# One-hot operands at an eight-byte pitch, fewer count columns, and an earlier slot stage in a four-layer graph network

## Chip, core and metric

The kernel runs on one NeuronCore of a Trainium2 chip. The metric is the device time of one execution in microseconds (us). Engine names are those of the profile: PE (TensorE matmul), PEld (its weight loads), DVE (VectorE), ACT (ScalarE), POOL (GpSimd), SP (SyncE, which here only issues transfers).

## The reference, cut to what matters

A graph of 6250 nodes with 64 features and 200000 edges, sorted by destination, goes through four layers. What the change touches are the sums over edges that the first layer normalises by, the number of edges that arrive at each node, and the message passing of the last layer:

```python
in_deg  = jnp.maximum(segment_sum(counts, dst, N), 1.0)    # counts = edge_weight, layer 0
out_deg = jnp.maximum(segment_sum(counts, src, N), 1.0)
w = counts * keep * rsqrt(out_deg[src] * in_deg[dst])
...
cnt = segment_sum(ones(E), dst, N)                         # layer 1, mean over arriving edges
...
msg = x[src] * edge_weight1                                # layer 3, three rounds
agg = segment_sum(msg, dst, N)
```

## The kernel before, in words

Edges are padded to 200704 and lie on the 128 partitions in 1568 columns. Node n is the pair (low 7 bits, n >> 7), so node sums live in a 128 x 49 table (`P` x `NT`). The program is a row of stages, each a block in which every engine has its own instruction list; a stage ends when all its engines have ended, and `clear` then resets the semaphores.

**`prepare` (L178)** is the first stage. SP loads the edge columns and then writes zeros over the accumulators and the `spread` buffer and copies `attr_g` (loop L249). DVE splits source and destination into low and high parts (`lo`, `hi`), cuts the edge weight into three bf16 parts (`parts`, L307 to L313), and then loops (L318): 49 iterations of two steps, 98 steps of `ST` = 16 edge columns. One step makes for both ends w (0 source, 1 destination) a one-hot of the high part (`hot[w][k][:, 0]`, 49 x 16, L323), a one-hot of the low part (`oh`, 128 x 16, L327), and three weighted copies of the former (`hot[w][k][:, 1:4]`, L332). PE (L402, L404) then adds, for each of the 16 edge columns t, a product of one-hots into PSUM: `out_bins` gets 3 x 49 weighted columns by source, `in_bins` 4 x 49 by destination (the unweighted count and three weighted parts). The edge column is the innermost index of every one-hot, so that the elements that PE reads for one t lie 16 bf16 elements, 32 bytes, apart:

```python
pe.matmul(out_bins, oh[0][k][:, :, t], hot[0][k][:, 1:1 + PARTS, :, t], ...)   # L402
mm = pe.matmul(in_bins, oh[1][k][:, :, t], hot[1][k][:, :, :, t], ...)         # L404
```

The one-hots are double-buffered by k; DVE waits on `binned` (L321) until PE has finished the step before last, PE waits on `oh_made`. After the loop DVE, PE and ACT work out counts, degrees and the first edge of each node (`first_idx`, L337 to L388).

**`graph_layers` (L2515)** runs layers 0 to 2 (stages `nodes0` to `nodes3`). It uses `rs_in`, `rs_out` (the roots of the degrees), the counts, and the first and last edge of each node.

**`take_slots` (L2172)** runs after it. POOL fetches for each node its first `CAP` = 64 edges as records of two words (source, `edge_weight1`) in 49 indirect transfers of 512 bytes a row (L2192); DVE then splits them into `fields` (L2205 to L2225), reading a word at every eight bytes. **`scatter_rows` (L2229)** turns the fields into dense blocks. Its DVE loop (L2322 to L2331) makes one-hots in groups of `UQ` = 4 edges, so that PE (L2277) reads moving and stationary operands at an eight-byte pitch. **`dense_layers`** and `finish` end the program. Behind `nc.If(falls > 0)` stands a general path that the given input does not take.

Of the kernel before, what the change touches and what calls it, by code (L numbers as in the profile page):

```python
# [56 lines left out]
CAP = 64  # L57
LASTN = NODES - (NT - 1) * P
# [13 lines left out]
def bcast(ap, shape):  # L72

    return ap.to_broadcast(shape)
# [12 lines left out]
class Core:  # L87


    def __init__(self, nc, ctx):  # L90
# [21 lines left out]
        self.unsorted = sb("unsorted", [1, 1], I32)  # L112
        self.trash = sb("trash", [P, 1])
# [64 lines left out]
def prepare(c, x_in, src_cols, dst_cols, ew_cols, ew1_cols, dst_seq, dst_prev, src_rows, attr_g):  # L178
# [1981 lines left out]
class Slots:  # L2160

    def __init__(self, c, ctx):

        def sb(name, shape, dt):
            return ctx.enter_context(c.nc.sbuf_tensor("slots_" + name, shape, dt))

        self.fields = sb("fields", [P, FIELDS, NTP, CAP], BF16)
        self.ident = sb("ident", [P, P], BF16)
        self.values = sb("values", [P, P, UQ], BF16)


def take_slots(c, slots, recs):  # L2172

    nc = c.nc
    ctx, sb, sem, sems = stage(c, "take_slots")
    fields = slots.fields
    with ctx:
        rec = sb("rec", [P, NT, 2 * CAP], I32)
        part = sb("part", [P, NT, CAP], I32)
        left = sb("left", [P, NT, CAP])  # L2180
        col_i = sb("col_i", [P, P], I32)
        slot = sb("slot", [P, CAP])
        made, step = sem("made"), sem("step")
        weight = rec[:, :, :].bitcast(F32).rearrange("p n (s k) -> p n s k", k=2)[:, :, :, 1]
        node = rec[:, :, :].rearrange("p n (s k) -> p n s k", k=2)[:, :, :, 0]
        block = ctx.enter_context(nc.Block())

        @block.gpsimd
        def _(g):
            g.iota(col_i[:, :], pattern=[[1, P]], base=0, channel_multiplier=0).then_inc(made, 1)  # L2190
            for t in range(NT):
                g.indirect_dma_start(rec[:, t, :], None, recs[:, :],  # L2192
                                     bass.IndirectOffsetOnAxis(ap=c.first_idx[:, t:t + 1], axis=0))\
                    .then_inc(c.gathered[0], 16)

        @block.vector
        def _(v):
            v.wait_ge(made, 1)
            v.tensor_copy(slots.values[:, :, :], bcast(col_i[:, :].unsqueeze(2), [P, P, UQ])).then_inc(step, 1)
            v.tensor_copy(slot[:, :], col_i[:, 0:CAP]).then_inc(step, 1)  # L2200
            v.tensor_copy(slots.ident[:, :], c.ident[:, :]).then_inc(step, 1)
            v.memset(fields[:, :, NT:NTP, :], 0.0).then_inc(step, 1)
            v.wait_ge(c.gathered[0], 16 * NT)
            v.wait_ge(step, 4)
            v.tensor_scalar(part[:, :, :], node, P - 1, None, ALU.bitwise_and).then_inc(step, 1)  # L2205
            v.wait_ge(step, 5)
            v.tensor_copy(fields[:, 0, 0:NT, :], part[:, :, :]).then_inc(step, 1)
            v.wait_ge(step, 6)
            v.tensor_scalar(part[:, :, :], node, 7, None, ALU.logical_shift_right).then_inc(step, 1)
            v.wait_ge(step, 7)  # L2210
            v.tensor_copy(fields[:, 1, 0:NT:2, :], part[:, 0:NT:2, :]).then_inc(step, 1)
            v.tensor_scalar(fields[:, 1, 1:NT:2, :], part[:, 1:NT:2, :], float(NT), None, ALU.add)\
                .then_inc(step, 1)
            v.tensor_tensor(left[:, :, :], bcast(slot[:, :].unsqueeze(1), [P, NT, CAP]),
                            bcast(c.cnt[:, :].unsqueeze(2), [P, NT, CAP]), ALU.is_lt).then_inc(step, 1)
            v.wait_ge(step, 10)
            v.tensor_tensor(left[:, :, :], left[:, :, :], weight, ALU.mult).then_inc(step, 1)
            v.wait_ge(step, 11)
            v.tensor_copy(fields[:, 2, 0:NT, :], left[:, :, :]).then_inc(step, 1)
            for j in range(PARTS - 1):  # L2220
                v.wait_ge(step, 12 + 2 * j)
                v.tensor_tensor(left[:, :, :], left[:, :, :], fields[:, 2 + j, 0:NT, :], ALU.subtract)\
                    .then_inc(step, 1)
                v.wait_ge(step, 13 + 2 * j)
                v.tensor_copy(fields[:, 3 + j, 0:NT, :], left[:, :, :]).then_inc(step, 1)  # L2225
    clear(c, sems)


# [297 lines left out]
def build(nc, ins, out):  # L2526

    with ExitStack() as ctx:
# [4 lines left out]
        prepare(c, *first)  # L2533
        graph_layers(c, ins, w0, w1, w2)
        with ExitStack() as held:
            slots = Slots(c, held)
            take_slots(c, slots, ins["recs"])
            scatter_rows(c, slots)
# [3 lines left out]
        finish(c, out)  # L2542
        with nc.If(falls > 0):
            c.round = "general_"
            prepare(c, *first)
            sort_edges(c, ins["dst_cols"], ins["dst_seq"], ins["attr_rows"])
            lay_out_sorted(c)
            graph_layers(c, ins, w0, w1, w2)
# [56 lines left out]
```

## Time and profile before

| what | value |
|---|---|
| median of 3 runs | 13373.33 us (13370.53 to 13383.13) |
| profiled execution, its own time | 13375.18 us |
| its span (first to last instruction) | 13373.6 us |
| PE busy over the span | 8188.5 us (61%) |
| DVE busy | 6205.7 us (46%) |
| POOL busy | 7541.9 us (56%) |
| DMA, mean | 134 GB/s |

A row of instructions names the source line, the engine, the operation and its output and inputs. "Idle before" is the time for which that engine stood still just before the instruction, with what ended it. Matmul durations include the time through the array, so that neighbours overlap: the pace of PE is read from starts. Shares over the whole span mix stages with different limits; the first stage, up to about 1045 us, is read by itself.

### The profile page before, as it was taken

The numbers are of one execution on the slowest core, as the hardware profiler recorded it, in microseconds if no ns is written. First come the engines' busy times: TensorE is split into PE (matmuls) and PEld (weight loads), VectorE is DVE, ScalarE is ACT, GpSimd is POOL, SyncE is SP. The second block draws the span as 40 slices with busy tenths as digits, with TensorE's granted clock in tenths as the row PEclk, the third lists the DMA queues.
The fourth block names the chain that finished last, engine by engine and source line by source line (L and its number), as shares of the span: only waits on it lengthen the run. The fifth ranks groups of instructions, "written<-read, shape, count | busy, mean of one in ns | idle before, by whom it ended". The sixth has DMA issues, their size and how long they took to land. (4 is left out here: it accounts for less than half of the span.)

```text
span 13373.6 us, 137456 instructions
## 1 busy us (share of the span) xinstructions
PE 8188.5 (61%) x39920; PEld 5186.2 (39%) x39920; DVE 6205.7 (46%) x9292; ACT 2046.2 (15%) x3450; POOL 7541.9 (56%) x6600
## 2 busy tenths in 40 slices
PE   8994444444344434443678888566666628887887
PEld 4443333333333333332444444333333317774333
DVE  5554555555555555554222222255565548883000
ACT  0000000000000000000111111122222215552000
POOL 0005888888888888887477777477777750000000
PEclk9999999999999999999798988677777759989998
DMA  9003555555555555554244444255555523337998
GB/s 405 22 0 76 91 91 92 91 92 89 92 91 91 90 90 93 91 92 76 74 106 105 105 104 106 50 144 146 147 148 146 147 64 140 140 143 308 406 405 358
DMA packets 1774960, 1787.82 MB, mean 134 GB/s; under 512 B 972712, under 2 KB 1591051, under 8 KB 1741419
## 3 DMA queue, kind: packets, MB, share of 16 engines
q1 hardware_dynamic: 781178, 1257.70, 28.0%
q0 software_dynamic: 386880, 374.80, 16.7%
q10 hardware_dynamic: 606816, 154.16, 5.1%
q8 instruction: 57, 0.93, 0.0%
q14 instruction: 29, 0.23, 0.0%
HBM read 1290.69 MB, written 521.85 MB: 136 GB/s over the span
## 5 line engine op out<-in xcount | busy, mean ns | idle before, releaser
L879 POOL DMA_INDIRECT acc<-edges_to_acc,edges_acc_idx x1576 | 2495.3, 1583 | 486.0 <-issue 480.2
L1035 PE MATMUL psQ<-ident,edges_v_s 128*64 128x128 f32 x1568 | 405.4, 414 | 2826.8 <-issue 2826.8
L893 POOL DMA_INDIRECT edges_rows<-node_table,edges_idx x1568 | 1636.6, 1044 | 481.0 <-issue 450.8
L1743 POOL DMA_INDIRECT edges_rows<-node_table,edges_idx x1568 | 1627.3, 1038 | 492.0 <-issue 470.5
L1345 POOL DMA_INDIRECT edges_rows<-node_table,edges_idx x1568 | 1479.5, 944 | 603.0 <-issue 467.4
L1035 PEld LDWEIGHTS psQ<-ident,edges_v_s 128*64 128x64 f32 x1568 | 210.4, 158 | 3000.7 <-issue 2972.2
L1364 DVE TENSOR_TENSOR_SCAN edges_scn<-edges_flg,edges_scn,psP 64x512 f32<-64x512 bf16 x392 | 498.5, 1272 | 1462.4 <-PE psP L1401 1462.4
L2277 PE MATMUL psP<-scatter_hot_w,scatter_oh 128*128 128x98 bf16 x9600 | 914.2, 272 | 216.3 <-DVE scatter_hot_w L2331 216.3
L953 DVE TENSOR_TENSOR edges_act_in<-edges_rows,psP 128x256 f32<-128x256 f32 x392 | 165.2, 421 | 1847.3 <-DMA edges_rows<-node_table,edges_idx 1847.3
L2423 PE MATMUL psP<-dense_chunk,h 128*64 128x448 f32 x2058 | 849.6, 568 | 202.3 <-DMA dense_chunk<-at 200.8
L2277 PEld LDWEIGHTS psP<-scatter_hot_w,scatter_oh 128*128 128x128 bf16 x9600 | 867.3, 118 | 261.5 <-issue 251.3
L1064 ACT COPY edges_to_acc<-psP 128x256 f32<-128x256 f32 x392 | 145.9, 372 | 4799.6 <-PE psP L1042 4117.8
L404 PE MATMUL psQ<-prepare_hot,prepare_oh 128*128 128x196 bf16 x1568 | 850.4, 542 | 0.0
L2425 PE MATMUL psP<-dense_chunk,h 128*64 128x448 f32 x2058 | 849.7, 568 | 0.0
L402 PE MATMUL psQ<-prepare_hot,prepare_oh 128*128 128x147 bf16 x1568 | 713.4, 455 | 38.2 <-DVE prepare_hot L332 38.2
L1042 PEld LDWEIGHTS psP<-edges_v_d,edges_same 128*128 128x128 f32 x3136 | 717.2, 334 | 14.5
L1776 DVE TENSOR_TENSOR_SCAN edges_scn<-edges_flg,edges_scn,edges_msg 64x512 f32<-64x512 bf16 x392 | 500.5, 1277 | 467.5 <-ACT edges_msg L1859 467.5
L1042 PE MATMUL psP<-edges_v_d,edges_same 128*128 128x64 f32 x3136 | 708.6, 408 | 0.0
L2302 ACT COPY scatter_stag<-psP 128x784 f32<-128x784 f32 x400 | 632.1, 1580 | 491.7 <-PE psP L2277 491.7
L1807 PE MATMUL psP<-ident,edges_rows 128*128 128x128 f32 x1568 | 352.8, 366 | 539.5 <-DMA edges_rows<-node_table,edges_idx 539.2
L2394 POOL MEMSET dense_hidden<- 1x896 f32 x2 | 1.6, 837 | 1180.3 <-POOLq L145 1180.3
L995 DVE TENSOR_TENSOR_SCAN edges_scn<-edges_flg,edges_scn,psQ 64x512 f32<-64x512 bf16 x392 | 498.6, 1272 | 329.1 <-PE psQ L1035 329.1
(275 smaller groups left out, 14658.0 us busy)
## 6 DMA issues: line engine op xcount, KB each, us to landing
dense_chunk<-at SPq DMA_DIRECT2D x147, 3136.0 KB, 24.3
edges_drow<-spread SPq DMA_DIRECT2D x784, 256.0 KB, 4.3
at<-scatter_stag SPq DMA_DIRECT2D x100, 1568.0 KB, 8.2
scans<-edges_outr ACTq DMA_DIRECT2D x294, 512.0 KB, 6.5
spread<-prepare_zeros SPq DMA_DIRECT2D x98, 1024.0 KB, 17.0
edges_srow<-src_rows SPq DMA_DIRECT2D x392, 256.0 KB, 3.6
edges_flg<-flags SPq DMA_DIRECT2D x784, 128.0 KB, 3.7
edges_rows<-node_table,edges_idx POOLq DMA_INDIRECT x4704
```

What stands on the lines that cost most here:

```text
L402: pe.matmul(out_bins, oh[0][k][:, :, t], hot[0][k][:, 1:1 + PARTS, :, t], start=False, stop=False, skip_group_check=True)
L404: mm = pe.matmul(in_bins, oh[1][k][:, :, t], hot[1][k][:, :, :, t], start=False, stop=False, skip_group_check=True)
L879: g.indirect_dma_start(c.acc[t][:, :], bass.IndirectOffsetOnAxis(ap=acc_idx[r][:, t:t + 1], axis=0), to_acc[r][:, t, :], None, compute_op= ...
L893: g.indirect_dma_start(rows[u][:, t, :], None, c.table[:, :], bass.IndirectOffsetOnAxis(ap=idx[k][:, col:col + 1], axis=0))\
L1035: mm = pe.transpose(ps_t[r][:, t * P:(t + 1) * P], v_s[r][:, t, :], c.ident[:, :])
L1042: mm = pe.matmul(ps_m[:, t * F:(t + 1) * F], same[r][:, t, :], v_d[r][:, t, :], start=True, stop=True)
L1345: g.indirect_dma_start(rows[u][:, t, :], None, c.table[:, :], bass.IndirectOffsetOnAxis(ap=idx[k][:, col:col + 1], axis=0))\
L1743: g.indirect_dma_start(rows[u][:, t, :], None, c.table[:, :], bass.IndirectOffsetOnAxis(ap=idx[k][:, col:col + 1], axis=0))\
L2277: mm = pe.matmul(ps_rows[r][:, t, 0:2 * NT], oh[u % 2][:, q, :, e], hot_w[u % 2][:, p, q, :, e], start=(p == 0), stop=(p == PARTS - 1))
L2302: a.copy(stag[half][:, :, :, t0:t0 + STEP].rearrange("p b n t -> p t b n"), ps_rows[h][:, :, 0:2 * NT].rearrange("p t (b n) -> p t b n", b ...
L2423: pe.matmul(ps_sum[n % 2][0], c.h[:, s, :], chunk[m % RING][:, 0:NB, q, :], start=(s == 0), stop=False, skip_group_check=True)
L2425: mm = pe.matmul(ps_sum[n % 2][1], c.h[:, s, :], chunk[m % RING][:, NB:2 * NB, q, :], start=(s == 0), stop=False, skip_group_check=True)
```

## The change

The stage `prepare` gets one-hots in groups of four edges, like those of `scatter_rows`: the tile is `[P, TQ, NT, UQ]` with `TQ` = 4 groups of `UQ` = 4 edges, and the elements that PE reads for one edge lie 4 bf16 elements, eight bytes, apart. The destination side keeps only its unweighted one-hot: `in_bins` has 49 columns in place of 196, and the weighted copies are made for the source side alone, in three instructions. The weighted in-degree is summed on DVE in `take_slots` from the fetched records instead; these have three words now (`RW` = 3: source, `edge_weight1`, `edge_weight`), 768 bytes a row, read at every twelve bytes. `take_slots` moves from behind `graph_layers` to right behind `prepare`, and takes over the work on counts, degrees and first edges. The tiles that it shares (`Slots`) are allocated before `prepare`. The old `prepare` remains as `prepare_general` for the general path. The core of the diff, `prepare` first:

```diff
-        oh = [[sb(f"oh{w}{k}", [P, P, ST], BF16) for k in range(2)] for w in range(2)]
-        hot = [[sb(f"hot{w}{k}", [P, 1 + PARTS, NT, ST], BF16) for k in range(2)] for w in range(2)]
+        oh = [[sb(f"oh{w}{k}", [P, TQ, P, UQ], BF16) for k in range(2)] for w in range(2)]
+        hot = [[sb(f"hot{w}{k}", [P, (1 + PARTS, 1)[w], TQ, NT, UQ], BF16) for k in range(2)] for w in range(2)]
...
+                    n = i * 2 + k
+                    def of(a):
+                        return a[:, bass.ds(n * ST, ST)].rearrange("p (q e) -> p q e", e=UQ).unsqueeze(2)
+                    v.wait_ge(binned, n - 1 + LEAD)
+                    for w in range(2):
+                        v.tensor_tensor(hot[w][k][:, 0, :, :, :],
+                                        bcast(slots.values[:, 0:NT, :].unsqueeze(1), [P, TQ, NT, UQ]),
+                                        bcast(of(hi[w]), [P, TQ, NT, UQ]), ALU.is_equal).then_inc(oh_made, 1)
+                    for w in range(2):
+                        v.tensor_tensor(oh[w][k][:, :, :, :],
+                                        bcast(slots.values[:, :, :].unsqueeze(1), [P, TQ, P, UQ]),
+                                        bcast(of(lo[w]), [P, TQ, P, UQ]), ALU.is_equal).then_inc(oh_made, 1)
+                    v.wait_ge(oh_made, n * 7 + 1 + LEAD)
+                    for p in range(PARTS):
+                        v.tensor_tensor(hot[0][k][:, 1 + p, :, :, :], hot[0][k][:, 0, :, :, :],
+                                        bcast(of(parts[:, p, :]), [P, TQ, NT, UQ]), ALU.mult).then_inc(oh_made, 1)
...
+                    pe.wait_ge(oh_made, (i * 2 + k) * 7 + 7 + LEAD)
+                    for t in range(ST):
+                        q, e = t // UQ, t % UQ
+                        pe.matmul(out_bins, oh[0][k][:, q, :, e], hot[0][k][:, 1:1 + PARTS, q, :, e],
+                                  start=False, stop=False, skip_group_check=True)
+                        mm = pe.matmul(in_bins, oh[1][k][:, q, :, e], hot[1][k][:, 0, q, :, e],
+                                       start=False, stop=False, skip_group_check=True)
+                    mm.then_inc(binned, 1)
```

Then `take_slots`, of which the gather and the new sum stand here, and the order of the stages:

```diff
+            g.memset(ones[:, :], 1.0).then_inc(made, 1)
+            g.wait_ge(placed, 1)
+            for t in range(NT):
+                g.indirect_dma_start(rec[:, t, :], None, recs[:, :],
+                                     bass.IndirectOffsetOnAxis(ap=c.first_idx[:, t:t + 1], axis=0))\
+                    .then_inc(c.gathered[0], 16)
...
+            v.tensor_copy(c.first_idx[:, :], c.first[:, :]).then_inc(placed, 1)
...
+            v.tensor_tensor(slot_m[:, :, :], bcast(slot[:, :].unsqueeze(1), [P, NT, CAP]),
+                            bcast(c.cnt[:, :].unsqueeze(2), [P, NT, CAP]), ALU.is_lt).then_inc(step, 1)
...
+            v.wait_ge(c.gathered[0], 16 * NT)
...
+            v.tensor_tensor(slot_w[:, :, :], weight, slot_m[:, :, :], ALU.mult).then_inc(step, 1)
+            v.wait_ge(step, 17)
+            v.tensor_reduce(deg[:, 0, :], slot_w[:, :, :], AX, ALU.add).then_inc(step, 1)
...
-        prepare(c, *first)
-        graph_layers(c, ins, w0, w1, w2)
         with ExitStack() as held:
             slots = Slots(c, held)
+            prepare(c, slots, ins["x"], ins["src_cols"], ins["dst_cols"], ins["ew_cols"],
+                    ins["dst_seq"], ins["dst_prev"], ins["src_rows"], ins["attr_g"])
             take_slots(c, slots, ins["recs"])
+            graph_layers(c, ins, w0, w1, w2)
             scatter_rows(c, slots)
```

What this moves shows in the order of the instructions. On DVE, one step of the loop in `prepare` (of its second `hot` on; REGISTER_ALU and ISA rows set registers or wait; numbers behind a name are partitions and elements). Before:

```order
L323 TENSOR_TENSOR prepare_hot<-prepare_columns,prepare_hi 128x784
L327 REGISTER_ALU
L327 TENSOR_TENSOR prepare_oh<-prepare_columns,prepare_lo 128x2048
L327 REGISTER_ALU
L327 TENSOR_TENSOR prepare_oh<-prepare_columns,prepare_lo 128x2048
L331 ISA
L332 REGISTER_ALU
L332 TENSOR_TENSOR prepare_hot<-prepare_hot,prepare_parts 128x2352
L331 REGISTER_ALU
L332 TENSOR_TENSOR prepare_hot<-prepare_hot,prepare_parts 128x2352
```

The same piece of the changed kernel:

```order
L314 TENSOR_TENSOR prepare_hot<-slots_values,prepare_hi 128x784
L318 REGISTER_ALU
L318 TENSOR_TENSOR prepare_oh<-slots_values,prepare_lo 128x2048
L318 REGISTER_ALU
L318 TENSOR_TENSOR prepare_oh<-slots_values,prepare_lo 128x2048
L321 ISA
L323 REGISTER_ALU
L323 TENSOR_TENSOR prepare_hot<-prepare_hot,prepare_parts 128x784
L323 ISA
L323 TENSOR_TENSOR prepare_hot<-prepare_hot,prepare_parts 128x784
L323 ISA
L323 TENSOR_TENSOR prepare_hot<-prepare_hot,prepare_parts 128x784
```

Two products of 2352 elements became three of 784; the four comparisons kept their sizes.

On POOL, from the end of `prepare` to the first instruction of `nodes0` (`nodes_turned_sb`). Before:

```order
L271 AFFINE_SELECT after<-after 128x128
L181 UNCONDITIONAL_BRANCH
L151 UNCONDITIONAL_BRANCH
L155 ISA
L145 UNCONDITIONAL_BRANCH
L726 UNCONDITIONAL_BRANCH
L728 MEMSET nodes_turned_sb 1x896
```

In the changed kernel:

```order
L265 AFFINE_SELECT after<-after 128x128
L197 UNCONDITIONAL_BRANCH
L153 UNCONDITIONAL_BRANCH
L157 ISA
L147 UNCONDITIONAL_BRANCH
L382 UNCONDITIONAL_BRANCH
L384 MEMSET take_slots_ones 128x128
L387 DMA take_slots_rec<-in_recs,first_idx 128x192 x49
L354 UNCONDITIONAL_BRANCH
L153 UNCONDITIONAL_BRANCH
L157 ISA
L147 UNCONDITIONAL_BRANCH
```

The 49 indirect transfers stand between the two stages now, with rows of 192 words (128 before), and one more stage boundary.

On DVE, the end of `take_slots` and the start of `scatter_rows` before:

```order
L2222 TENSOR_TENSOR take_slots_left<-take_slots_left,slots_fields 128x3136
L2225 CAST slots_fields<-take_slots_left 128x3136
L2177 UNCONDITIONAL_BRANCH
L2308 UNCONDITIONAL_BRANCH
L2249 UNCONDITIONAL_BRANCH
L2249 ISA
L2321 ISA
L2322 TENSOR_TENSOR scatter_oh<-slots_values,scatter_turn 128x2048
```

In the changed kernel the layer norm at the end of `nodes3` stands there:

```order
L963 RECIPROCAL nodes_ln_rstd<-nodes_ln_root 128x49
L965 SCALAR_TENSOR_TENSOR h<-h,nodes_ln_rstd 128x3136
L2186 UNCONDITIONAL_BRANCH
L2550 UNCONDITIONAL_BRANCH
L2491 UNCONDITIONAL_BRANCH
L2491 ISA
L2563 ISA
L2564 TENSOR_TENSOR scatter_oh<-slots_values,scatter_turn 128x2048
```

Nothing stands between `nodes3` and `scatter_rows` any more.

## Rows read from the trace of the kernel before

**Rows 1.** The page's head and its first part: busy time of each engine.
```profile
span 13373.6 us, 137456 instructions
PE 8188.5 (61%) x39920; PEld 5186.2 (39%) x39920; DVE 6205.7 (46%) x9292; ACT 2046.2 (15%) x3450; POOL 7541.9 (56%) x6600
```

**Rows 2.** Groups by line, first stage: count | busy us, mean ns | idle before.
```profile
L404 PE MATMUL psQ<-prepare_hot,prepare_oh 128*128 128x196 bf16 x1568 | 850.4, 542 | 0.0
L402 PEld LDWEIGHTS psQ<-prepare_hot,prepare_oh 128*128 128x128 bf16 x1568 | 232.6, 148 | 234.8 <-DVE prepare_hot L332 38.7
L323 DVE TENSOR_TENSOR prepare_hot<-prepare_columns,prepare_hi 128x784 bf16<-128x784 bf16 x196 | 102.3, 563 | 408.1 <-PE psQ L404 407.6 <-DVE prepare_parts L313 0.5
```

**Rows 3.** Timeline of PE in the steady loop: start us, duration us, engine, line.
```profile
1000.16 0.45 PE L402 MATMUL psQ<-prepare_hot,prepare_oh 128*128 128x147 bf16 x1
1000.43 0.55 PE L404 MATMUL psQ<-prepare_hot,prepare_oh 128*128 128x196 bf16 x1
1000.80 0.45 PE L402 MATMUL psQ<-prepare_hot,prepare_oh 128*128 128x147 bf16 x1
```

**Rows 4.** Timeline: DVE's first step, and the last matmul of the loop.
```profile
36.88 1.04 DVE L323 TENSOR_TENSOR prepare_hot<-prepare_columns,prepare_hi 128x784 bf16<-128x784 bf16 x2 [0.48 <-DVE prepare_parts L313]
37.84 2.35 DVE L327 TENSOR_TENSOR prepare_oh<-prepare_columns,prepare_lo 128x2048 bf16<-128x2048 bf16 x2
40.12 2.67 DVE L332 TENSOR_TENSOR prepare_hot<-prepare_hot,prepare_parts 128x2352 bf16<-128x2352 bf16 x2
42.70 1.04 DVE L323 TENSOR_TENSOR prepare_hot<-prepare_columns,prepare_hi 128x784 bf16<-128x784 bf16 x2
...
1036.57 0.54 PE L404 MATMUL psQ<-prepare_hot,prepare_oh 128*128 128x196 bf16 x1
```

**Rows 5.** Windows in the first stage: length, PE, PEld, DVE, ACT, POOL, granted clock, DMA share, GB/s.
```profile
350.00:355.00 5.00, 5.00 (x17) 2.38 (x16) 3.42 (x3) 0.00 (x0) 0.00 (x0) 1.00 0.19 80
```

**Rows 6.** Timeline of scatter_rows, where operands lie eight bytes apart.
```profile
11209.61 4.57 PE L2277 MATMUL psP<-scatter_hot_w,scatter_oh 128*128 128x98 bf16 x48 [0.24 <-DVE scatter_hot_w L2331]
...
11211.56 2.75 DVE L2331 TENSOR_TENSOR scatter_hot_w<-scatter_hot,scatter_turn 128x1568 bf16<-128x1568 bf16 x3
...
11214.23 1.22 DVE L2322 TENSOR_TENSOR scatter_oh<-slots_values,scatter_turn 128x2048 bf16<-128x2048 bf16 x1
...
11214.45 4.58 PE L2277 MATMUL psP<-scatter_hot_w,scatter_oh 128*128 128x98 bf16 x48 [0.26 <-DVE scatter_hot_w L2331]
```

**Rows 7.** Windows of PE there: length, busy, granted clock, DMA share, GB/s.
```profile
11209.00:11210.00 1.00, 0.76 (x10) 0.50 0.00 0
11211.00:11212.00 1.00, 1.00 (x14) 1.00 0.00 0
```

**Rows 8.** Timeline: the end of prepare and the first DVE instruction of nodes0.
```profile
1041.60 0.19 DVE L370 CAST first_idx<-first 128x49 int32<-128x49 f32 x1
...
1045.48 0.11 DVE L740 MEMSET nodes_w<- 1x64 f32 x1 [1.60 <-PEq L145]
```

**Rows 9.** Timeline of take_slots: its first instruction, its gather, its DVE passes, the next stage.
```profile
10924.48 0.23 POOL L2190 IOTA take_slots_col_i<- 128x128 int32 x1 [33.50 <-ACTq L2177]
...
10925.17 0.95 POOL L2192 DMA_INDIRECT take_slots_rec<-in_recs,first_idx  x1 [0.46 <-issue]
...
10987.70 1.79 DVE L2205 TENSOR_SCALAR take_slots_part<-take_slots_rec 128x3136 int32<-128x3136 int32 x1 [62.10 <-DMA take_slots_rec<-in_recs,first_idx]
...
10998.44 3.42 DVE L2217 TENSOR_TENSOR take_slots_left<-take_slots_left,take_slots_rec 128x3136 f32<-128x3136 f32 x1
...
11015.76 0.61 PEld L2263 LDWEIGHTS psQ<-slots_ident,slots_fields 128*128 x5 [192.90 <-issue]
```

**Rows 10.** Groups by line, whole span: indirect transfers on POOL, and the scan on DVE.
```profile
L879 POOL DMA_INDIRECT acc<-edges_to_acc,edges_acc_idx x1576 | 2495.3, 1583 | 486.0 <-issue 480.2 <-DMA acc<-edges_to_acc,edges_acc_idx 5.8
L2192 POOL DMA_INDIRECT take_slots_rec<-in_recs,first_idx x49 | 46.2, 944 | 15.1 <-issue 15.1
L995 DVE TENSOR_TENSOR_SCAN edges_scn<-edges_flg,edges_scn,psQ 64x512 f32<-64x512 bf16 x392 | 498.6, 1272 | 329.1 <-PE psQ L1035 329.1
```

More of the change, by code:

```diff
@@ L57 @@
 CAP = 64
+RW = 3
 LASTN = NODES - (NT - 1) * P
@@ L112, in __init__ @@
         self.unsorted = sb("unsorted", [1, 1], I32)
+        self.fall_sum = sb("fall_sum", [P, 1])
         self.trash = sb("trash", [P, 1])
@@ L172, in stage, with __init__, sb @@
     return ctx, sb, sem, sems
-def prepare(c, x_in, src_cols, dst_cols, ew_cols, ew1_cols, dst_seq, dst_prev, src_rows, attr_g):
+class Slots:
+    def __init__(self, c, ctx):
+        def sb(name, shape, dt):
+            return ctx.enter_context(c.nc.sbuf_tensor("slots_" + name, shape, dt))
+        self.fields = sb("fields", [P, FIELDS, NTP, CAP], BF16)
+        self.ident = sb("ident", [P, P], BF16)
+        self.values = sb("values", [P, P, UQ], BF16)
+        self.number = sb("number", [P, CAP], F32)
@@ L179, in prepare, with prepare_general @@
+def prepare_general(c, x_in, src_cols, dst_cols, ew_cols, ew1_cols, dst_seq, dst_prev, src_rows, attr_g):
     nc = c.nc
@@ L2157, in layer_nodes @@
     clear(c, sems)
[L2160 to L2226, printed above, removed]
@@ L2544, in build @@
             c.round = "general_"
-            prepare(c, *first)
+            prepare_general(c, *first)
             sort_edges(c, ins["dst_cols"], ins["dst_seq"], ins["attr_rows"])
@@ L2577, in arrays @@
     ew1 = padded(a.pop("edge_weight1")[:, 0], 0)
-    recs = np.zeros((EP + CAP, 2), np.int32)
+    recs = np.zeros((EP + CAP, RW), np.int32)
     recs[:EP, 0] = src
+    ew = padded(a.pop("edge_weight"), 0)
     recs[:EP, 1] = ew1.view(np.int32)
+    recs[:EP, 2] = ew.view(np.int32)
     prev = np.full(EP, -1, dst.dtype)
@@ L2585, in arrays @@
         dst_seq=dst.reshape(P, EC), dst_prev=prev.reshape(P, EC),
-        ew_cols=cols(padded(a.pop("edge_weight"), 0)),
+        ew_cols=cols(ew),
         ew1_cols=cols(ew1), recs=recs,
```

232 lines of the change are left out of this document (added).

## The prediction

> **What bounds the kernel now.** I read the page's head first: PE is busy 61% of 13373.6 us, POOL 56%, DVE 46% [rows 1]. No engine fills the span, so the stages have to be read one by one, and only two are touched in their work: the first one, and the slot stage.
>
> In the first stage the groups by line come next. DVE's first comparison of a step stands idle 408.1 us, and 407.6 of them end with PE's last matmul of an earlier step [rows 2]; PE shows no idle time before L404. So PE sets the pace. The timeline gives that pace: the 147-column matmul keeps the next one waiting 0.27 us, the 196-column one 0.37 us [rows 3]. From DVE's second step at 42.70 to the end of the last matmul, 1036.57 + 0.54 = 1037.11, there are 1568 pairs: 994.4 / 1568 = 0.634 us a pair, or 1.85 ns for each of the 343 moving columns. The weight loads (148 ns [rows 2]) don't show in it, since both times go with the columns alone. The loop in all, from DVE's first instruction at 36.88 [rows 4], takes 1000.2 us.
>
> DVE by itself would need 5.82 us a step (36.88 to 42.70 [rows 4]), PE 16 x 0.634 = 10.1. The transfers that SP issues beside the loop are nearly over by 355 us: their share falls to 0.19 in that window [rows 5]. So nothing but PE holds the stage after that.
>
> **The new step on PE.** A pair has 147 + 49 = 196 columns in place of 343, and they lie 8 bytes apart in place of 32. The trace has that pitch in `scatter_rows`: 48 matmuls of 98 columns take 4.57 us, 95 ns each, 0.97 ns a column, weight loads included [rows 6]. From below, a pair takes 196 x 0.97 = 190 ns. From above, the 49-column matmul can be no cheaper than those of 98 columns, because its weight load is as long: 143 + 95 = 238 ns. Sixteen pairs make 3.0 to 3.8 us; I take 3.8. The first burst there began at a granted clock of 0.50 and took 4.57 us, a later one at full clock 4.58 [rows 6, 7]: a lower clock doesn't lengthen such a burst.
>
> **The new step on DVE.** Two comparisons of 784 take 0.96 us and two of 2048 take 2.28, from start to start [rows 4]. The products go from two of 2352 elements to three of 784. One of 2352 takes (42.70 - 40.12) / 2 = 1.29, one of 1568 in groups of four takes (11214.23 - 11211.56) / 3 = 0.89 [rows 4, 6]; 0.40 less for 784 fewer, so one of 784 takes 0.49. The step is 0.96 + 2.28 + 1.47 = 4.71 us. PE's 3.8 lie beside the next step, so DVE sets the pace. If that cover went, they would come on top (a rival below). The wait on `binned` then ends before DVE comes to it.
>
> 98 x 4.71 + 3.8 for PE's last step = 465.4 us against 1000.2: **-534.8**. Turning back at the loop's end costs DVE between nothing and the 0.3 us by which POOL's transfers follow each other without a cause (15.1 / 49 [rows 10]), 49 times: 0 to 15 us. I take 0, since DVE's idle time in the old loop is put down to PE almost whole. SP's transfers end at some 355 us, before DVE's new end at about 500, and cost nothing; PE's and DVE's work under them goes on as after them.
>
> **The moved stage.** Before, 8.4 us lay between the last matmul (1037.11) and `nodes0` (1045.48 [rows 8]). Now there come one more stage boundary, 1.6 (the idle time before that instruction), and the way to `first_idx`, 1041.79 - 1037.11 = 4.7, with less queued in front of it. POOL waits for that, and 49 transfers wait behind POOL. Their gather takes 10987.70 - 10925.17 = 62.5, and the way from there to the next stage 28.1 [rows 9]. In that way the mask leaves for the time under the gather and the product with `edge_weight` takes its place, one pass for another; the sum over 64 slots is new, 3.4 by the pass of equal size [rows 9], and small operations on 49 or 98 columns add some 1.0. The root on ACT runs beside the passes that follow. Sum 1.6 + 4.7 + 62.5 + 28.1 + 4.4 = 101.3: **+92.9**. Counts, end indices and the mask lie under the gather and cost nothing.
>
> Where the stage stood, 10924.48 to 11015.76 goes [rows 9]: **-91.3**; `scatter_rows` begins at the boundary where it began.
>
> Two sizes are not in the trace. Rows of 768 bytes: from below 944 ns a transfer, as for 512; from above 1583, as for the accumulating one [rows 10], 49 x 0.64 = 31 us. I take 944, because POOL writes as many descriptors as before and no wait on a transfer shows there. Reads at twelve bytes, four passes: from below no loss, because the pass that reads every eight bytes takes 3.42 us for 3136 elements, 1.09 ns each; from above the scan's 1272 / 512 = 2.48 ns an element [rows 9, 10], which adds 2 x 6.0 + 2 x 4.4 = 21 us. I take **+3**, near the lower end, as the step from eight to twelve bytes is small.
>
> **Sum.** -534.8 + 92.9 - 91.3 + 3 = -530.2. The profiled execution took 13375.2 us (span 13373.6 and 1.6 around it), 1.9 above the median of the runs: 13375.2 - 530.2 - 1.9 = **12843 us**. The graph layers and the dense layers keep their instructions and cost what they did.
>
> **Rivals.**
>
> A: *PE stays the bound.* If a column costs 1.85 ns whatever the pitch, a step takes 16 x 196 x 1.85 = 5.80 us: 98 x 1.09 more, and 2.0 at the end, 12952. The 0.97 ns of the eight-byte matmuls speak against it [rows 6]; for it only that those stand in another stage. Chance 0.04. The Trainium skill ("SBUF — State Buffer", section on the DMA port swizzle) says that SBUF is read in lines of 16 bytes and that full bandwidth needs at least two hits in each; eight bytes is that limit. By it A would be out and PE would run a column a cycle, 82 ns a pair at 2.4 GHz (an estimate); the trace agrees that the pitch counts, but shows 0.97 ns, not 0.42, and DVE is the bound by either.
>
> B: *Short matmuls uncover the weight loads.* If both 148 ns loads of a pair stand beside 190 ns of columns, a step takes 16 x 0.486 = 7.8 us: 98 x 3.07 + 4, 13148. Against it: 48 loads and 48 matmuls in 4.57 us leave less than one load's length each [rows 6], and the old pace has no room for loads. Chance 0.03. The Trainium skill ("TensorE: Matmul & The Clock Gate", section "The mechanism") states this rival as a rule: loads overlap running matmuls only when the row group differs, and here all use the same 128 rows. The trace disagrees.
>
> C: *No overlap.* If DVE and PE took turns, a step would be 4.71 + 3.8: 98 x 3.8 = 372 more, 13215. That would be the change not doing what it says with its two buffers; the old loop overlaps with the same waits [rows 2]. Chance 0.02.
>
> D: *The four-element groups slow DVE.* The step has 8016 elements in seven instructions, with some 0.09 us fixed each. At the 1.09 ns of 4-byte passes it takes 9.3 us: 450 more, 13293, chance 0.01. If every group broke the stream as the scan's recurrence does, 2.48 ns, a step takes 20.5 us: **slower, 14390**, chance 0.01. It turns into a loss from 1.19 ns an element on, where a step takes 10.1. Against both: the products in groups of four, at 0.89 us for 1568 [rows 6].
>
> **How the numbers follow.** The forecast has 0.89. Its own range: down by a DVE step of 4.6 (11 us) and some 6 us of drift, as the three runs spread 13; up by 15 for the loop, 31 for the rows and 18 for the reads, which need not meet: 12826 to 12895. That holds about nine tenths of 0.89, so 8 in 10, and needs none of the rivals. About 0.2% (27 us) is what a measurement of this kernel can tell from no change. Forecast, A, B, C and the milder D are faster; the worse D is slower, 0.01; 0.01 is left for a D that just cancels.
>
> **What would show it.** In the new profile: DVE steps of 4.7 us from start to start with no idle time before the first comparison, PE with 0.9 us or more of idle time in each step, waiting for the last product; the loop over at about 500 us; the gather still 62 us long; `nodes0` at about 600; scatter's first matmul 1 to 2 us after the `nodes3` write lands. Steps of 5.8 or more with PE busy throughout would mean A or B; PE starting only when DVE stops, and DVE when PE stops, C; comparisons of 2048 longer than 1.3 us, D. A gather above 70 us, or integer passes above 3 us, would put the time at the upper end.

## The result, and the profile after

The changed kernel takes **12837.98 us** (median of four runs, 12836.26 to 12839.19) beside 13373.69 of the kernel before on the same chip: a ratio of 0.9598, interval 0.9582 to 0.9615. The forecast was 12843. The profiled execution spans 12837.1 us where 13373.6 stood [rows 1], 536.5 less.

The page's head, first part:

```profile
span 12837.1 us, 137651 instructions
PE 7504.0 (58%) x39920; PEld 4992.5 (39%) x39920; DVE 6102.6 (48%) x9390; ACT 2047.3 (16%) x3450; POOL 7537.8 (59%) x6599
```

PE's busy time falls by 684 us and DVE's by 103. Most of both belongs to the first stage. Its groups by line, of the stretch from 36 to 560 us (count | busy us, mean ns | idle before, and what ended it):

```profile
L338 PE MATMUL psQ<-prepare_hot,prepare_oh 128*128 128x147 bf16 x1568 | 305.4, 318 | 182.3 <-DVE prepare_hot L323 182.3
L338 PEld LDWEIGHTS psQ<-prepare_hot,prepare_oh 128*128 128x128 bf16 x1568 | 196.2, 125 | 221.2 <-DVE prepare_hot L323 204.9
L314 DVE TENSOR_TENSOR prepare_hot<-slots_values,prepare_hi 128x784 bf16<-128x784 bf16 x196 | 101.1, 555 | 0.5 <-DVE prepare_parts L300 0.5
```

The wait has changed sides. DVE's first comparison stood idle 408.1 us, 407.6 of it for PE [rows 2]; now it stands 0.5 us, before the loop, and PE stands 182.3 us for DVE's products, 37.5 of it before the first step and some 1.5 in each step after that. The timeline of DVE gives the new step (start us, duration us, engine, line; x2 and x3 are instructions taken together):

```profile
36.96 1.04 DVE L314 TENSOR_TENSOR prepare_hot<-slots_values,prepare_hi 128x784 bf16<-128x784 bf16 x2 [0.48 <-DVE prepare_parts L300]
37.92 2.35 DVE L318 TENSOR_TENSOR prepare_oh<-slots_values,prepare_lo 128x2048 bf16<-128x2048 bf16 x2
40.19 1.51 DVE L323 TENSOR_TENSOR prepare_hot<-prepare_hot,prepare_parts 128x784 bf16<-128x784 bf16 x3
41.62 1.03 DVE L314 TENSOR_TENSOR prepare_hot<-slots_values,prepare_hi 128x784 bf16<-128x784 bf16 x2
46.28 1.03 DVE L314 TENSOR_TENSOR prepare_hot<-slots_values,prepare_hi 128x784 bf16<-128x784 bf16 x2
```

46.28 - 41.62 = 4.66 us a step. The timeline of PE at the beginning of a step, at the last step, and at the last pair:

```profile
46.41 0.31 PE L338 MATMUL psQ<-prepare_hot,prepare_oh 128*128 128x147 bf16 x1 [1.50 <-DVE prepare_hot L323]
46.54 0.23 PE L340 MATMUL psQ<-prepare_hot,prepare_oh 128*128 128x49 bf16 x1
46.59 0.32 PE L338 MATMUL psQ<-prepare_hot,prepare_oh 128*128 128x147 bf16 x1
...
493.42 0.32 PE L338 MATMUL psQ<-prepare_hot,prepare_oh 128*128 128x147 bf16 x1 [1.50 <-DVE prepare_hot L323]
...
496.37 0.23 PE L340 MATMUL psQ<-prepare_hot,prepare_oh 128*128 128x49 bf16 x1
```

A pair follows the next in 0.19 us, 0.14 of it behind the 147 columns and 0.05 behind the 49, where 0.64 stood [rows 3]. The loop ends at 496.60.

The moved stage, on the timeline of POOL and DVE: `first_idx`, the first, the third and the last of the 49 transfers with the mask pass (L443) beside them, two of the passes on the records, and the next stage's first instruction:

```profile
500.86 0.19 DVE L422 CAST first_idx<-first 128x49 int32<-128x49 f32 x1
501.35 1.12 POOL L387 DMA_INDIRECT take_slots_rec<-in_recs,first_idx  x1 [2.33 <-DVE first_idx L422]
503.29 3.42 DVE L443 TENSOR_TENSOR take_slots_slot_m<-slots_number,cnt 128x3136 f32<-128x3136 f32 x1
504.02 3.51 POOL L387 DMA_INDIRECT take_slots_rec<-in_recs,first_idx  x1 [0.30 <-issue]
564.10 0.95 POOL L387 DMA_INDIRECT take_slots_rec<-in_recs,first_idx  x1 [0.30 <-issue]
566.69 2.25 DVE L449 TENSOR_SCALAR take_slots_slot_i<-take_slots_rec 128x3136 int32<-128x3136 int32 x1 [59.93 <-DMA take_slots_rec<-in_recs,first_idx]
572.96 4.35 DVE L454 TENSOR_TENSOR take_slots_slot_w<-take_slots_rec,take_slots_slot_m 128x3136 f32<-128x3136 f32 x1
601.21 0.11 DVE L1051 MEMSET nodes_w<- 1x64 f32 x1 [1.08 <-PEq L147]
```

And the place that the stage left, where `nodes3` writes its rows and `scatter_rows` begins, on the timeline of SP's queue and PE. Before, the write stood here, and `scatter_rows` began at 11015.76 [rows 9]:

```profile
10914.77 0.38 SPq L1899 DMA_DIRECT2D node_table<-h  x1
```

In the changed kernel:

```profile
10466.33 0.38 SPq L2210 DMA_DIRECT2D node_table<-h  x1
10476.74 0.79 PE L2505 MATMUL psQ<-slots_ident,slots_fields 128*128 128x128 bf16 x5 [101.95 <-ACTq L2528]
```

The books, in us: the loop 1000.2 to 459.6, -540.6; from the last matmul to `nodes0` 8.4 to 104.6, +96.2; from the `nodes3` write to `scatter_rows` 101.0 to 10.4, -90.6; the layers between -4.2 and the rest +2.6, neither of them edited. Sum -536.6, against 536.5 in the spans.

### The profile page after: what moved, and what is told of

It is laid out like the page before. It is cut to its first block and busy times, and to the rows that moved or that the text cites. A ratio compares the mean times of both kernels' runs of the same rounds, so it can differ in the third digit from the quotient of the medians.

```text
span 12837.1 us, 137651 instructions
## 1 busy us (share of the span) xinstructions
PE 7504.0 (58%) x39920; PEld 4992.5 (39%) x39920; DVE 6102.6 (48%) x9390; ACT 2047.3 (16%) x3450; POOL 7537.8 (59%) x6599
## 5 line engine op out<-in xcount | busy, mean ns | idle before, releaser
L1700 PEld LDWEIGHTS psP<-ident,edges_rows 128*128 128x128 f32 x3136 | 443.8, 216 | 508.8 <-DMA edges_rows<-node_table,edges_idx 310.1
L2139 PE MATMUL psQ<-edges_act,edges_w 128*64 128x512 f32 x784 | 589.1, 843 | 83.7 <-ACT edges_act L2167 83.2
```

The lines of the kernel that those rows point to most:

```text
L2139: pe.matmul(ps_m[r], w2[:, :], act[r][:, :], start=True, stop=True).then_inc(mixed, 1)
```

## Experiments

Four chips took the experiments, and the layers between `nodes0` and `scatter_rows`, which no experiment edits, took from 9872.9 to 9897.6 us in the traces of the kernels that have the moved stage. On one chip they agree within 5 us (9872.9 to 9877.1 on one, 9884.1 to 9889.0 on the next, 9888.5 and 9890.6 on the third; the fourth has one trace). So each experiment is also read by the moment at which `nodes0` begins: 601.21 in the changed kernel. Times of the kernel before on the four: 13378.63, 13376.67, 13386.97 and 13381.48.

### The pitch: 32, 16 and 4 bytes in place of 8

One constant of the changed kernel, and a table of values of that width:

```
+    PQ = 16                      (8 and 2 in the others)
-    TQ = ST // UQ
+    TQ = ST // PQ
-        oh = ... [P, TQ, P, UQ]
+        oh = ... [P, TQ, P, PQ]
```

Thirty-two bytes:

> The changed kernel with the edge column innermost again over all 16 (pitch 32 bytes), its 196 columns a pair kept. Theory (the pitch sets what a column costs PE, and PE is only out of the way because of it): 1.85 ns a column, 16 x 196 x 1.85 = 5.80 us a step against DVE's 4.66, so PE bound, 98 x 1.14 + 2.6 more: about 12953 us, DVE idle before its first comparison of each step. Rival (fewer columns did it, the pitch is immaterial): 0.187 us a pair as in the changed kernel, DVE bound, 12838.

Sixteen bytes:

> The changed kernel with groups of 8 edges (pitch 16 bytes). Theory (PE pays per 16-byte stretch that it touches, 1.85 ns, and two columns share one at 8 bytes): at 16 bytes each column has its own, so the same as at 32 bytes, about 12953 us and 5.8 us a step. Rival (the cost grows with the distance): between 0.94 ns at 8 bytes and 1.85 at 32, some 1.24 ns, 3.9 us a step, DVE bound, 12838.

Four bytes:

> The changed kernel with groups of 2 edges (pitch 4 bytes, runs of two elements on DVE). Theory: DVE is the bound and PE has room, so a cheaper column (0.47 ns by four columns to a stretch, 1.5 us a step) changes nothing: 12838 us, PE idle 3 us a step. Rival (DVE loses its pace with runs of two): at 1.09 ns an element 9.3 us a step, 13290. Second rival (weight loads of 0.127 us each bound short matmuls): PE's step stays at 3.0 us or above 2 x 16 x 0.09 = 2.9.

Measured: 12979.56, 12960.84 and 12838.37 us (two runs each; ratios 0.9702, 0.9688 and 0.9597). `nodes0` began 129.5, 114.6 and 0.1 us later than in the changed kernel. Timeline of 32 bytes, two pairs of PE and two steps of DVE:

```profile
299.69 0.46 PE L341 MATMUL psQ<-prepare_hot,prepare_oh 128*128 128x147 bf16 x1
299.97 0.28 PE L343 MATMUL psQ<-prepare_hot,prepare_oh 128*128 128x49 bf16 x1
300.07 0.46 PE L341 MATMUL psQ<-prepare_hot,prepare_oh 128*128 128x147 bf16 x1
...
304.14 1.04 DVE L317 TENSOR_TENSOR prepare_hot<-prepare_vals,prepare_hi 128x784 bf16<-128x784 bf16 x2 [1.24 <-PE psQ L343]
310.07 1.04 DVE L317 TENSOR_TENSOR prepare_hot<-prepare_vals,prepare_hi 128x784 bf16<-128x784 bf16 x2 [1.18 <-PE psQ L343]
```

Timeline of PE at 16 bytes, the same matmul of two pairs, one behind the other:

```profile
299.18 0.45 PE L341 MATMUL psQ<-prepare_hot,prepare_oh 128*128 128x147 bf16 x1
299.55 0.45 PE L341 MATMUL psQ<-prepare_hot,prepare_oh 128*128 128x147 bf16 x1
```

Timeline of PE at 4 bytes, at two places of one step:

```profile
60.46 0.23 PE L341 MATMUL psQ<-prepare_hot,prepare_oh 128*128 128x147 bf16 x1
60.56 0.23 PE L341 MATMUL psQ<-prepare_hot,prepare_oh 128*128 128x147 bf16 x1
...
61.62 0.30 PE L341 MATMUL psQ<-prepare_hot,prepare_oh 128*128 128x147 bf16 x1
61.79 0.30 PE L341 MATMUL psQ<-prepare_hot,prepare_oh 128*128 128x147 bf16 x1
```

Both wide pitches bring rival A to life: DVE waits for PE in every step, and the step is 5.93 us at 32 bytes and 5.84 at 16, where 5.80 was expected. The 27 us by which 32 bytes missed the expected 12953 are this, 98 x 0.13 = 13, and 13.5 us in the layers, which the edit doesn't touch (9889.0 against 9875.5 in the changed kernel). A pair of 196 columns takes 0.37 us at 32 bytes, 0.36 at 16, 0.19 at 8 and 0.10 at 4 (while the granted clock is 1.00): 1.9, 1.9, 0.95 and 0.5 ns a column. The price halves from 16 to 8 and again to 4. The pitch of the weights changes with that of the columns here, but it is the columns that are paid: with the same two weight loads, 147 columns more add 0.634 - 0.37 = 0.26 us to a pair at 32 bytes (the kernel before), 1.8 ns each, and 0.32 - 0.19 = 0.13 us at 8 bytes (the next experiment), 0.9 ns each. By the Trainium skill ("SBUF — State Buffer", section on the DMA port swizzle) two hits in a 16-byte line suffice for full bandwidth; the traces disagree, since four hits are twice as fast as two. At 4 bytes PE has more to spare and the time stays where it was: DVE sets the pace. What the pitch is worth depends on what has gone before it: 129.5 us come back when it alone is taken back, since the fewer columns stay, and 398.8 are gained when it comes first (below).

### Weighted destination columns again

The products with `hot[1]` and the 196-column matmul are put back; the sums that they make are not used.

```
+                    for p in range(PARTS):
+                        v.tensor_tensor(hot[1][k][:, 1 + p, ...], hot[1][k][:, 0, ...], ...)
-                        mm = pe.matmul(in_bins, oh[1][k][:, q, :, e], hot[1][k][:, 0, q, :, e],
+                        mm = pe.matmul(in_bins, oh[1][k][:, q, :, e], hot[1][k][:, :, q, :, e],
```

> The changed kernel with the weighted destination columns made and added again (their sums are not used). Theory (DVE bound): three more products of 784, 0.48 us each, 98 x 1.45 = 142 more, 12980 us; PE's step grows to 16 x 343 x 0.94 = 5.2 us and stays below DVE's 6.1. Rival (the pitch alone gave the gain and leaving out the columns is nothing): within 15 us of 12838.

Measured: 12984.81 us (ratio 0.9706), `nodes0` 142.0 later. DVE's timeline: a step of 310.74 - 304.66 = 6.08 us with no wait, three products more than 4.66.

```profile
304.66 1.22 DVE L314 TENSOR_TENSOR prepare_hot<-slots_values,prepare_hi 128x784 bf16<-128x784 bf16 x2
310.74 1.23 DVE L314 TENSOR_TENSOR prepare_hot<-slots_values,prepare_hi 128x784 bf16<-128x784 bf16 x2
```

At this pitch, dropping those columns pays on DVE, 98 x 1.43 = 140 us, and not on PE, whose 16 pairs of 0.32 us, 5.1 us, fit under 6.08 either way.

### The pitch alone, in the kernel before

Groups of four columns eight bytes apart in the old `prepare`, weighted destinations and the old place of the stage kept:

```
-        oh = ... [P, P, ST]                 hot = ... [P, 1 + PARTS, NT, ST]
+        oh = ... [P, TQ, P, UQ]             hot = ... [P, 1 + PARTS, TQ, NT, UQ]
```

> The kernel before with nothing changed but the one-hot operands: groups of four edge columns, eight bytes apart, three products of one part each in place of one over three parts; destination weights stay on TensorE and the slot records are fetched at their old place. Theory: TensorE falls below VectorE, and VectorE sets the step: two first comparisons 0.96, two second ones 2.27, six products 2.86, together 6.09 us; 98 steps 597 us and the last step's matmuls of 16 x (147 + 196) columns at 0.94 ns, 5.2 us, so 602 us where 1000 stood: about 12976 us (12968 to 12986). The version of the changed kernel with weighted destination columns has the same loop and gave 12984.8; then the moved fetch and the twelve-byte records cost 2.8 + 5.6 = about 8 us in all by the sums of the two places. Rival: the moved fetch itself saves time, and this kernel stays well above 12985: over 12995.

Measured: 12992.98 us beside 13386.97 (ratio 0.9705, 0.969 to 0.972). As a time this is above the expected 12968 to 12986 and below the rival's 12995; by the ratio, beside the 13376.67 of the chip before, it is 12982, as expected. `nodes0` begins at 646.71 in place of 1045.48: 398.8 earlier, as worked out. With the same loop the stage ahead of `nodes0` is 743.19 - 646.71 = 96.5 longer in the version above, and the stretch behind it 9984.6 - 9888.2 = 96.4 shorter (on two chips, so to within some us). So the move, with the longer records and the new sum, is worth nothing by itself; it makes the unweighted counts possible.

### Every matmul twice

Each pair goes a second time into other banks, whose sums are not used.

```
-                    for t in range(ST):
+                    for again, t in [(r, t) for r in range(2) for t in range(ST)]:
-                        pe.matmul(out_bins, ...
+                        pe.matmul(bins[again][0], ...
```

> The changed kernel with every matmul of the loop issued a second time into other banks of PSUM (sums not used), so that PE has twice the work and DVE the same. Theory (a pair costs 0.187 us whatever the granted clock, since reading the operands sets it): 2 x 16 x 0.187 = 5.97 us a step, PE bound, 98 x 1.31 + 3 more, about 12970 us. Rival (the 0.187 us came from the clock of 0.50 in most of the loop, and goes down when PE works without gaps at 1.00): 147 + 49 columns at 2.4 GHz are 0.082 us, 2.6 us a step, DVE bound, 12838.

Measured: 12984.33 us (ratio 0.9709), `nodes0` 133.0 later; in its profile 16 us more than in the changed kernel lie between the start of `scatter_rows` and the end, which the edit doesn't touch. Windows of this run and of the changed kernel (length; PE, PEld, DVE, ACT, POOL busy; granted clock; DMA share; GB/s):

```profile
299.70:302.30 2.60, 2.60 (x31) 2.32 (x29) 2.53 (x4) 0.00 (x0) 0.00 (x0) 1.00 1.06 444
```

```profile
299.70:300.70 1.00, 1.00 (x14) 0.95 (x12) 1.00 (x2) 0.00 (x0) 0.00 (x0) 0.52 1.03 426
```

PE now has no gaps and the granted clock is 1.00, its upper level of 2.4 GHz; in the changed kernel, with 1.5 us of idle time a step, the record shows 0.52 in this window, near the lower level of 1.2. A pair takes 0.19 us in both. So the lower clock costs this loop nothing at 8 bytes, as far as the record of the clock can be trusted (the last section has a stage where it can't). At 4 bytes it does show, where the pace changes with the record: 0.10 us a pair at 1.00 (60.40 to 61.10) and 0.16 at 0.50 (61.40 to 62.40).

### Two parts of the source weights

Only the first two bf16 parts of the weights are summed: one product and 49 columns fewer.

```
+    SP = 2
-                    for p in range(PARTS):
+                    for p in range(SP):
```

> The changed kernel with the source weights cut into two bf16 parts in place of three: one product less a step on DVE, 49 columns a pair less on PE. Theory (DVE bound): 98 x 0.48 = 47 us less, and 3 us less before the loop, about 12788. Rival (something else bounds the loop, its turn or PE's last step): less than 15 us.

Measured: 12784.13 us (ratio 0.9558, 0.9542 to 0.9574), `nodes0` 49.9 earlier; a step of DVE is 4.18 us. Cheaper matmuls alone changed nothing at 4 bytes; one product less on DVE pays in full. So DVE's instructions set the loop now.

### The third product on GpSimd

```
+                    g.tensor_tensor(hot[0][k][:, PARTS, ...], hot[0][k][:, 0, ...], ..., ALU.mult)
-                    for p in range(PARTS):
+                    for p in range(PARTS - 1):
```

> The changed kernel with the third weighted copy made by POOL in place of DVE. Theory (DVE bound and POOL free): DVE's step falls to 4.18 us, POOL's product of 784 elements may take up to 3 us beside it, 47 us less, about 12791. Rival (POOL and DVE get in each other's way at SBUF, or POOL needs longer than a step): no gain, or a loss up to 98 x 1 us, 12838 to 12940.

Measured: 12905.26 us (ratio 0.9649), 67 above the changed kernel, where the theory had a gain; `nodes0` 84.4 later in the profiled execution, the slowest of its four. Timeline of DVE and POOL:

```profile
300.06 1.03 DVE L325 TENSOR_TENSOR prepare_hot<-slots_values,prepare_hi 128x784 bf16<-128x784 bf16 x2
300.88 1.57 POOL L275 TENSOR_TENSOR prepare_hot<-prepare_hot,prepare_parts 128x784 bf16<-128x784 bf16 x1 [3.91 <-DVE prepare_hot L325]
301.01 3.65 DVE L330 TENSOR_TENSOR prepare_oh<-slots_values,prepare_lo 128x2048 bf16<-128x2048 bf16 x2
304.59 1.03 DVE L335 TENSOR_TENSOR prepare_hot<-prepare_hot,prepare_parts 128x784 bf16<-128x784 bf16 x2
305.54 1.03 DVE L325 TENSOR_TENSOR prepare_hot<-slots_values,prepare_hi 128x784 bf16<-128x784 bf16 x2
```

The two comparisons of 2048 take 3.65 us in place of 2.35. If the first stood still until POOL's product ended at 302.45 and both then took their usual 2.27 from start to start, the pair would end at 304.72; the next instruction starts at 304.59. The step is 305.54 - 300.06 = 5.48: 0.48 saved, 1.30 lost, 98 x 0.82 = 80 us. The Trainium skill ("SBUF — State Buffer", section "SBUF: two separate sides") has such a rule: DVE with two operands in SBUF and a GpSimd operation that reads SBUF hold a shared port pair in turn, for whole instructions. The trace agrees.

To part this from a wait of PE for POOL, the product was then added on POOL into a tile that nobody reads, with all else as in the changed kernel:

```
+                    g.tensor_tensor(unused[:, :, :, :], ..., ALU.mult).then_inc(third, 1)
```

> The changed kernel with one product per step added on GpSimd into a tile that nobody reads; VectorE and TensorE do all that they did, and nobody waits for GpSimd. It tells the two causes of the 67 us apart that the third product on GpSimd cost. Theory (VectorE's two-operand passes stop while GpSimd's product runs): the pair of second comparisons takes 3.65 us in place of 2.35 as it did there, 1.3 us x 98 steps, so 12838 + 127 = about 12965 us (12945 to 12985). Rival (TensorE's wait for GpSimd's product was the cost): 12838 us, with comparisons at 2.35 us.

Measured: 13012.54 us (ratio 0.9721), and neither expectation had the way. Timeline of POOL, then of DVE:

```profile
49.79 1.56 POOL L276 TENSOR_TENSOR prepare_unused<-slots_values,prepare_parts 128x784 bf16<-128x784 bf16 x1 [4.40 <-DVE prepare_hot L326]
55.67 443.03 POOL L276 TENSOR_TENSOR prepare_unused<-slots_values,prepare_parts 128x784 bf16<-128x784 bf16 x1 [4.32 <-DVE prepare_hot L326]
498.90 1.50 POOL L276 TENSOR_TENSOR prepare_unused<-slots_values,prepare_parts 128x784 bf16<-128x784 bf16 x1 [0.20 <-POOL prepare_unused L276]
...
49.91 3.65 DVE L331 TENSOR_TENSOR prepare_oh<-slots_values,prepare_lo 128x2048 bf16<-128x2048 bf16 x2
55.88 2.35 DVE L331 TENSOR_TENSOR prepare_oh<-slots_values,prepare_lo 128x2048 bf16<-128x2048 bf16 x2
```

For three steps the comparisons take 3.65 us, as expected. POOL's fourth product starts at 55.67 and ends at 498.70: it does not get in until DVE's last product of the loop is over, and the comparisons are back at 2.35. The 94 products that are left follow one another at 1.7 us, and the stage ends 164 us late. So the two engines exclude each other, and it isn't PE's wait; in the version above PE waited for POOL 6.5 us in all. Why POOL got in at each step there, apart from one product of 9.0 us, and not here, is open: there DVE stops as soon as the product is late, since PE waits for it, but this was not tried by itself.

### The field passes under the gather

`take_slots` waits for seven node columns at a time and does its passes on them, while POOL fetches the next.

```
-            v.wait_ge(c.gathered[0], 16 * NT)
+            for h in range(CHUNKS):
+                v.wait_ge(c.gathered[h], 16 * CHI)
```

> The changed kernel with the slot stage's passes after the gather in seven chunks of seven node columns, each as soon as its seven transfers have landed. Theory (the 33 us from the last landing to the stage's end lie bare on the path because every pass waits for all 49): about six sevenths of them go under the gather, fixed costs of 13 instructions a chunk stay, 24 to 28 us less, about 12812. Rival (DVE's passes slow POOL's issue of transfers, or the next layer waits for something else): less than 10 us.

Measured: 12817.13 us (ratio 0.9586, 0.957 to 0.9602), 21 less than the changed kernel; `nodes0` 20.5 earlier. Timeline, POOL and DVE in one of the chunks, the last transfer and `nodes0`:

```profile
534.64 0.73 DVE L458 TENSOR_TENSOR take_slots_slot_v<-take_slots_rec,take_slots_slot_m 128x448 f32<-128x448 f32 x1
534.66 1.51 POOL L389 DMA_INDIRECT take_slots_rec<-in_recs,first_idx  x1 [0.30 <-issue]
...
569.82 0.94 POOL L389 DMA_INDIRECT take_slots_rec<-in_recs,first_idx  x1 [0.30 <-issue]
...
580.74 0.11 DVE L1058 MEMSET nodes_w<- 1x64 f32 x1 [1.15 <-PEq L147]
```

Behind the last transfer 10.9 us are left in place of 37.1, but it is issued 5.7 us later than in the changed kernel (569.82 against 564.10): ten of the 49 transfers take 1.35 to 1.55 us in place of 0.95. So the gain is 26.2 less 5.7, and the 24 to 28 that were expected left out what the rival named, that DVE's passes slow POOL. Which passes do so is not settled: most of the ten begin beside a two-operand pass, as the exclusion above would have it, but three begin beside casts, which read one operand, with a two-operand pass only later (1.55 us at 536.48).

### Both together

Two parts and the passes under the gather, timed on two chips:

> The first stage with two bf16 parts of the source weights and the field passes of take_slots in seven chunks under the gather, together. Theory: the two lie one after the other on the path, so their gains add: 12784.1 - (12838.0 - 12817.1) = about 12763 us (12757 to 12770). Rival: the gains overlap (one takes back what the other gave, for example since the gather then starts while something else runs): 12784 or up to 12780.

> The same kernel as the one with two parts and the passes under the gather, timed a second time, since its first verdict (ratio 0.9558, interval 0.9545 to 0.9571) holds both theories. By its trace the node stage began 70.3 us earlier than in the changed kernel, the sum of 49.9 and 20.5, while the layers behind it, which neither edit touches, took 9888.5 us there and 9872.9 to 9875.5 us in the traces it is compared with. Theory (the two gains add; the layers vary from chip to chip): a ratio of 0.9542 (0.953 to 0.955), that is 12763 us beside a kernel before of 13376. Rival (something in the layers gives the second gain back): a ratio of 0.9558 again, and again 9888 us for the layers.

Measured: 12795.16 us beside 13386.97 (ratio 0.9558, 0.9545 to 0.9571), above the expected 12757 to 12770, and 12776.69 beside 13381.48 (0.9546, 0.9533 to 0.9559), inside the expected 0.953 to 0.955. `nodes0` begins at 530.90 and 531.88, 70.3 and 69.3 earlier than in the changed kernel: the two gains of 49.9 and 20.5 add up where they arise. The layers then took 9888.5 and 9897.6 us, 13 and 22 above the changed kernel's 9875.5. The version with POOL's unused product, which has neither edit, had 9890.6 on the first of these chips, so there the longer layers look like the chip's; the second chip has no other trace, and whether the kernel adds to them is not settled. By the time of the whole this version is not told from the one with two parts alone. Both beat the changed kernel and the one before.

## Why the prediction was right, step by step

**What bounded the loop.** Right: PE by its columns. The pitch alone took 398.8 us away, and DVE was next in line, as its step without waits had said.

**The step of DVE.** Right within about 1%: 4.71 forecast, 4.66 measured. The small surplus is the product of 784, put at 0.49 and measured at 1.43 / 3 = 0.48, and roundings of the other starts. Turning back at the loop's end cost nothing, as taken: the steps are 4.66 apart from one pass of the loop to the next.

**The step of PE.** The term that was mis-sized. "From above, the 49-column matmul can be no cheaper than those of 98 columns, because its weight load is as long" gave 3.8 us, which was taken; the lower bound of 3.0 was right. The 49-column matmul holds the next up 0.05 us, with weight loads of 125 ns. Two such loads are 250 ns, more than the 0.19 us of a pair, so they lie beside each other and beside the matmuls: a long load is no floor for a short matmul here. PE's last step took 496.60 - 493.42 = 3.18. It was worth 0.6 us here, because only the last step lies open. Loop in all: -540.6 against -534.8. That a lower clock costs such matmuls nothing came out right, but the rows it was read from don't carry it: the burst that began at 0.50 ran at 1.00 from about 11211 on [rows 7]. The doubled matmuls show it, 0.19 us a pair at either level.

**The moved stage.** +92.9 and +3 forecast, +96.2 measured; that it is so close is in part luck, since errors of some 3 us cancel. From the loop's end to the first transfer it took 501.35 - 496.60 = 4.8 in place of 1.6 + 4.7 = 6.3. The gather with its landing took 566.69 - 501.35 = 65.3 in place of 62.5: 47 of the transfers keep the 0.95 us of the shorter rows, but the first took 1.12 and the third 3.51. So "Counts, end indices and the mask lie under the gather and cost nothing" looks wrong by 2.6 us for the mask: the third transfer begins at 504.02, inside the mask's two-operand pass of 503.29 to 506.71, and ends at 507.53, 0.8 after it. In the kernel before, where the mask came after the gather, the third took 0.94; with the field passes under the gather and with POOL's unused product, which keep the new order, it took 3.51 and 3.49. The mask was not moved by itself. The way from the landing to the next stage took 34.5 with its boundary, against 28.1 + 4.4 + 3 = 35.5. The twelve-byte passes cost what was taken: 2.25 and 2.24 us in place of 1.79, 4.35 and 4.32 in place of 3.42, together 2.7. Where the stage stood, -90.6 against -91.3.

**The rivals.** A is what happens at 16 and 32 bytes, at 12961 and 12980 against its 12952. B: the loads stay covered; even with every matmul done twice a pair keeps its 0.19 us. C: PE's 3.0 us lie beside DVE's next step, or the doubled matmuls would have cost 98 x 3 = 294 us and not 133. D: the comparisons in groups of four take 2.35 us, as in the old form [rows 4]. The chances, with the 0.01 left for a loss that just cancels, add up to 1.01.

## What to carry to other kernels

In this loop a bf16 moving operand whose neighbouring columns lie 16 or 32 bytes apart costs TensorE twice what it costs at 8 bytes, and nearly four times what it costs at 4 while the granted clock is 1.00. Lay the columns close, and stop when another engine sets the pace. Once VectorE is the bound, count its instructions: a product less is worth its whole length in every step, and GpSimd is no place to put it while VectorE runs two-operand passes without a pause. Where an edit sits in one stage, read that stage's end in the trace as well as the time of the whole, since untouched stages vary by more than a small gain.

## What was not expected of the hardware

The granted clock on record can be at odds with the pace. In the stage that follows `nodes0` it reads 1.00 before and 0.50 after (windows, with the columns of those under "Every matmul twice"):

```profile
1045.00:5390.00 4345.00, 1759.85 (x7951) 1476.38 (x7951) 2224.41 (x4682) 251.80 (x671) 3468.14 (x2655) 1.00 0.50 91
```

```profile
602.00:4950.00 4348.00, 1763.59 (x7967) 1479.97 (x7968) 2237.24 (x4694) 252.10 (x672) 3470.95 (x2661) 0.50 0.47 91
```

The windows hold most of that stage. Yet it takes as long: from the first to the last of its commonest matmul 5063.9 us before and 5062.6 after, of 408 ns on average in both. In the kernel before the record of that stage can be checked, since a later stage does the same transpose of `edges_drow`. Its timeline of PE, four transposes each, first in the stage in question, then twice in the later one:

```profile
3043.66 1.11 PE L1014 MATMUL psP<-ident,edges_drow 128*128 128x128 f32 x4
9805.63 1.11 PE L1801 MATMUL psP<-ident,edges_drow 128*128 128x128 f32 x4
9808.98 0.66 PE L1801 MATMUL psP<-ident,edges_drow 128*128 128x128 f32 x4
```

The windows give a granted clock of 0.50 for the second and 1.00 for the third, and four transposes take 1.11 and 0.66 us: the pace goes with the record there. For the first they give 1.00, and it takes 1.11; in that stage no transpose of this kind takes under 417 ns, while in the later one the shortest takes 272. So it ran at the pace of the lower level before as well as after. The mean clock of the run fell from 0.903 to 0.679 and cost nothing that the books show. It looks as if the record in that stage kept the level at which the stage before had left it; that is not shown.

The other surprise was POOL's wait of 443 us: VectorE, by keeping two-operand passes coming, shut GpSimd out for a whole loop.
